# A graph layer's final norm: the root on ScalarE and VectorE, and the heavy row tiles in the middle

## What was changed

The order of the tiles at the end puts the four heavy ones behind the sixteenth light one, and the gathers follow the tiles one by one, the three of a heavy tile together. GpSimd no longer takes the norm's root. ScalarE takes the square root of var + eps (both times the degree) for a group, and VectorE the reciprocal r of it and one Newton step, r * (1.5 - 0.5 * v * r * r), ahead of the shift. In the tile loop, the last tile's first gather is issued ahead of the last degrees.

```diff
@@ -34,6 +34,7 @@
 Z_PAIRS = 8
 U_AHEAD = 2
 S_AHEAD = 12
+FULL_AT = 16
 
 
 def make_plan():
@@ -56,10 +57,9 @@
         visits.append(seen)
     full = [R + v for R, left in todo.items() if left for v in range(2)]
     rest = [R for R in range(TILES) if R not in full]
-    ends = rest + full
-    first = [(R, s) for R in full for s in todo[R // 2 * 2]]
-    late = [(R, NS - 1) for R in rest] + first + [(R, NS - 1) for R in full]
+    ends = rest[:FULL_AT] + full + rest[FULL_AT:]
     lasts = {R: (*todo[R // 2 * 2], NS - 1) for R in ends}
+    late = [(R, s) for R in ends for s in lasts[R]]
     return order, late, visits, ends, lasts
 
 
@@ -143,7 +143,6 @@
     stats = sb("stats", [P, Z_PAIRS, 24])
     root = sb("root", [P, TILES])
     diag = sb("diag", [P, DIAGS, P])
-    assert ENDS == list(range(TILES))
 
     xT_bank, h_even, h_odd, list_bank, *y_banks = [
         ctx.enter_context(nc.psum_tensor(f"s_bank{k}", [P, 512], f32)) for k in range(8)]
@@ -167,7 +166,7 @@
     ring_ld = [sem(f"ring_ld{k}") for k in range(RING)]
     spread_ok, y_ps, acc_ok, u_ok = sem("spread_ok"), sem("y_ps"), sem("acc_ok"), sem("u_ok")
     root_ok, diag_ok = sem("root_ok"), sem("diag_ok")
-    var_ok, rstd_ok, shift_ok, y_ok = sem("var_ok"), sem("rstd_ok"), sem("shift_ok"), sem("y_ok")
+    var_ok, sd_ok, shift_ok, y_ok = sem("var_ok"), sem("sd_ok"), sem("shift_ok"), sem("y_ok")
     stored = [sem(f"stored{k}") for k in range(Z_PAIRS)]
     link, bad_ok, bad_ps, flag_ok = sem("link"), sem("bad_ok"), sem("bad_ps"), sem("flag_ok")
 
@@ -337,14 +336,25 @@
                                              ACT.Identity, bias=stat(k, 20 + v), scale=stat(k, 18 + v))
                 i.then_inc(y_ok, 1)
 
+            def deviations(q):
+                act.wait_ge(var_ok, q + 1)
+                nc.scalar.activation(stat_group(q, 18, 2), stat_group(q, 16, 2), ACT.Sqrt).then_inc(sd_ok, 1)
+
             turned = 0
+            rooted = 0
             for k in range(PAIRS):
                 sums_out(k)
+                if rooted < len(GROUPS_END) and GROUPS_END[rooted][-1] <= k - 1:
+                    deviations(rooted)
+                    rooted += 1
                 for _ in range(2):
                     if GROUPS_END[group_of[turned]][-1] <= k - U_AHEAD:
                         normal(turned)
                         turned += 1
             for k in range(turned, PAIRS):
+                while rooted <= group_of[k]:
+                    deviations(rooted)
+                    rooted += 1
                 normal(k)
 
         @block.tensor
@@ -518,32 +528,19 @@
                 nc.gpsimd.tensor_tensor(root[:, both], deg[:, both], dinv[:, both], ALU.mult).then_inc(root_ok, 1)
 
             for t in range(TILES):
+                if t == TILES - 1:
+                    gather(*GATHERS[t][0])
                 if t % 2 == 1:
                     degrees(t // 2)
-                for R, s in GATHERS[t]:
+                for R, s in GATHERS[t][t == TILES - 1:]:
                     gather(R, s)
                 if t % 2 == 1 and t < TILES - 1:
                     roots(t // 2)
 
-            def finish(q):
-                m = len(GROUPS_END[q])
-                pool.wait_ge(var_ok, q + 1)
-                nc.gpsimd.tensor_tensor(stat_group(q, 18, 2), stat_group(q, 16, 2),
-                                        half_neg[:, 0:2 * m].rearrange("p (k v) -> p k v", v=2),
-                                        ALU.pow).then_inc(rstd_ok, 1)
-
-            ended = 0
-            end_at = {R: max(n for n, g in enumerate(LATE) if g[0] == R) for R in ENDS}
             for n, (R, s) in enumerate(LATE):
                 gather(R, s)
                 if n == 1:
                     roots(PAIRS - 1)
-                while ended < len(GROUPS_END) and end_at[ENDS[2 * GROUPS_END[ended][-1] + 1]] <= n - 10:
-                    finish(ended)
-                    ended += 1
-            while ended < len(GROUPS_END):
-                finish(ended)
-                ended += 1
 
         @block.vector
         def _(dve):
@@ -691,7 +688,12 @@
                 return stat_group(q, 12, 4).rearrange("p k (v t) -> p k v t", t=2)[:, :, :, which]
 
             def shift(q):
-                dve.wait_ge(rstd_ok, q + 1)
+                rstd, low = stat_group(q, 18, 2), stat_group(q, 22, 2)
+                dve.wait_ge(sd_ok, q + 1)
+                then(nc.vector.reciprocal(rstd, rstd))
+                then(nc.vector.scalar_tensor_tensor(low, stat_group(q, 16, 2), -0.5, rstd, ALU.mult, ALU.mult))
+                then(nc.vector.tensor_tensor(low, low, rstd, ALU.mult))
+                then(nc.vector.scalar_tensor_tensor(rstd, low, 1.5, rstd, ALU.add, ALU.mult))
                 nc.vector.scalar_tensor_tensor(stat_group(q, 20, 2), means(q, 0), -1.0, stat_group(q, 18, 2),
                                                ALU.mult, ALU.mult).then_inc(shift_ok, 1)
 
@@ -702,7 +704,7 @@
                 ending(k)
                 q = group_of[k]
                 if k == GROUPS_END[q][-1]:
-                    first, m = GROUPS_END[q][0], len(GROUPS_END[q])
+                    first, m = ENDS[2 * GROUPS_END[q][0]] // 2, len(GROUPS_END[q])
                     nc.vector.scalar_tensor_tensor(
                         stat_group(q, 16, 2),
                         deg[:, 2 * first:2 * (first + m)].rearrange("p (k v) -> p k v", v=2), EPS, means(q, 1),
```

## What the kernel has to compute

```python
A = adj + eye(N)
deg = A.sum(axis=1)
dinv = where(deg > 0, rsqrt(deg), 0)
A = A * dinv[:, None] * dinv[None, :]
h = concatenate([x[:2048] @ weightr, x[2048:] @ weightd])
y = leaky_relu(A @ h + bias, 0.01)
z = x + y
out = (z - mean(z)) / sqrt(var(z) + 1e-5)     # over the 256 channels of a row
```

## Baseline

| what | value |
|---|---|
| median of three runs | 300.05 us (299.18 to 301.87) |
| profiled execution, its own time | 301.91 us |
| profiled execution, span | 300.3 us |
| busy over the span: DVE / ACT / PE / POOL | 240.2 / 186.9 / 175.5 / 129.1 us |
| busy in 250 to 260 us: DVE / ACT / PE / POOL | 9.62 / 4.58 / 6.58 / 8.27 us |
| busy in 270 to 280 us: DVE / ACT / PE / POOL | 3.60 / 2.07 / 2.31 / 7.66 us |
| ScalarE's table loads in the whole span | 1, of 1.283 us, at its start |

### One profiled run, no edit

How to read it: one execution, slowest core, us unless ns; L and a number is a source line. 1 busy time by engine, 2 the same in 40 slices (tenths; PEclk the granted TensorE clock), 3 DMA queues, 4 the chain that set the end, 5 groups by cost and what they waited for, 6 DMA issues and landing times.

```text
span 300.3 us, 3064 instructions
## 1 busy us (share of the span) xinstructions
PE 175.5 (58%) x722; PEld 136.7 (46%) x722; DVE 240.2 (80%) x535; ACT 186.9 (62%) x241; POOL 129.1 (43%) x175
## 2 busy tenths in 40 slices
PE   1415515425337993549339959699898866530930
PEld 0313414324225883338228748586665544320820
DVE  1798499899989989949998996999479499994150
ACT  2457876876788877897865767798712254442051
POOL 6010101101246510510616674747677888888110
PEclk9999977576556999758957997979799999995685
DMA  6999999999999999999999999995333355555112
GB/s 230 406 414 425 413 414 422 410 418 415 403 414 411 399 415 411 411 407 416 364 372 417 406 405 404 402 400 182 89 104 107 87 186 161 153 178 161 35 70 75
DMA packets 32331, 93.18 MB, mean 310 GB/s; under 512 B 4019, under 2 KB 16950, under 8 KB 32310
## 3 DMA queue, kind: packets, MB, share of 16 engines
q1 hardware_dynamic: 23094, 76.16, 63.6%
q0 software_dynamic: 4608, 12.59, 13.9%
q10 hardware_dynamic: 4608, 4.20, 4.1%
HBM read 84.54 MB, written 8.39 MB: 310 GB/s over the span
## 4 chain that ended last, share of the span: by engine, by line
DMA 27%; DVE 27%; PE 13%; issue 12%; ACT 8%; POOL 6%; SPq 2%; ACTq 2%; DVEq 0%
DMA s_raw<-in_adj_dram 25%; DVE s_found L568 13%; ACT s_junk L306 5%; PE s_bank L419 5%; PE s_bank L371 4%; POOL s_ring L494 4%; DVE s_spread L617 3%; PE s_bank L407 3%; DMA s_ring<-rows,s_lane_idx 2%; DVE s_raw L677 2%; DVE s_stats L681 2%; SPq L239 2%; DVE s_raw L674 2%; POOL s_stats L531 1%; ACTq L279 1%
## 5 line engine op out<-in xcount | busy, mean ns | idle before, releaser
L568 DVE FIND_INDEX8 s_found<-s_ones,s_raw 128x8 uint32<-128x1416 f32 (+1 forms) x96 | 150.8, 1582 | 0.0
L306 ACT ACTIVATE s_junk<-s_raw 128x4120 bf16<-128x4120 f32 x31 | 112.9, 3641 | 39.9 <-DMA s_raw<-in_adj_dram 39.8
L494 POOL DMA_INDIRECT s_ring<-rows,s_lane_idx x96 | 95.0, 989 | 31.3 <-issue 22.7
L371 PE MATMUL s_bank<-s_weights,s_x_cols 128*128 128x256 f32 x128 | 50.5, 563 | 67.1 <-ACT s_x_cols L266 44.9
L419 PE MATMUL s_bank<-s_ring,s_spread 128*128 128x256 f32 x192 | 61.7, 417 | 24.2 <-DMA s_ring<-rows,s_lane_idx 22.5
L371 PEld LDWEIGHTS s_bank<-s_weights,s_x_cols 128*128 128x128 f32 x128 | 35.1, 286 | 76.7 <-issue 64.9
L407 PE MATMUL s_bank<-s_acc,s_ident 128*128 128x256 f32 x160 | 52.5, 412 | 6.4 <-ACT s_acc L322 6.4
L419 PEld LDWEIGHTS s_bank<-s_ring,s_spread 128*128 128x128 f32 x192 | 36.9, 204 | 39.3 <-issue 15.5
L502 POOL TENSOR_SCALAR s_deg<-s_sums 128x2 f32<-128x2 f32 x15 | 3.7, 245 | 115.0 <-ACT s_junk L306 115.0
L407 PEld LDWEIGHTS s_bank<-s_acc,s_ident 128*128 128x128 f32 x160 | 32.0, 207 | 11.3 <-ACT s_acc L322 6.9
L336 ACT ACTIVATE s_raw<-s_raw,s_stats 128x256 f32<-128x256 f32 x32 | 16.7, 590 | 24.0 <-DVE s_stats L695 24.0
(11 more groups left out here) (68 smaller groups left out, 141.9 us busy)
## 6 DMA issues: line engine op xcount, KB each, us to landing
s_raw<-in_adj_dram SPq DMA_DIRECT2D x64, 704.0 KB, 11.5
s_raw<-in_adj_dram SPq DMA_DIRECT2D x32, 640.0 KB, 9.6
s_x_all<-in_x_dram SPq DMA_DIRECT2D x8, 512.0 KB, 10.8
rows<-s_acc ACTq DMA_DIRECT2D x32, 128.0 KB, 7.2
out_dram<-s_raw SPq DMA_DIRECT2D x16, 256.0 KB, 2.6
s_ring<-rows,s_lane_idx POOLq DMA_INDIRECT x96, 4.1
s_weights<-in_L_gnn_weightr_dram SPq DMA_DIRECT2D x1, 256.0 KB, 8.4
s_weights<-in_L_gnn_weightd_dram SPq DMA_DIRECT2D x1, 256.0 KB, 14.3
```

Of the source, the lines that this page charges most:

```text
L306: nc.scalar.activation(junk[:, :], raw[:, t % RAW, :], ACT.Abs, accum_out=sums[:, t:t + 1]).then_inc(sum_ok, 1)
L371: i = nc.tensor.matmul(h_banks[m % 2][:, v * C:(v + 1) * C], x_cols[:, m % 2, v * KC + k, :], weights[:, side, k, :], start=(k == 0), stop ...
L494: nc.gpsimd.indirect_dma_start(rows, None, tables[s], bass.IndirectOffsetOnAxis(ap=lane_idx[:, R * NS + s:R * NS + s + 1], axis=0)).then_i ...
L568: return nc.vector.max_index(found[:, t // BATCH % 2, t % BATCH, s, :], ones[:, 0:K], seg_cols(t, s, K))
```

## A guess before measuring

It took GpSimd's gather queue and a nearly full VectorE as two limits: gathers, TensorE and tail ending at 283.5 us, VectorE's remaining work at 284.5. Adding 1.5 us for waits gave 286 us, range 281 to 294.

## Measured

Change in run time: -2.4%.

The changed kernel takes 293.07 us in the median of six runs (292.76 to 294.82), the kernel before 300.43 us in the six beside them. The ratio is 0.976, with a 95% interval of 0.9728 to 0.9793: 2.4% faster, about 7.4 us. The likeliest case of the prediction was 286 us, 14 us of gain: the direction was right, and half of the gain did not come.

A forecast was written before the change was run, and what follows sets the result against it.

The forecast's parts named there:

- The likeliest case of the prediction: Whole kernel: 286 us, range 281 to 294, with chance 0.88 for faster by over 1%.
- this work in its sum, at 7 us: VectorE: four operations added to each of nine groups, about 0.75 us a group, 7 us in all.
- The step that failed: VectorE's last third: from 238.5 us, nine pairs at 3.2 us, Newton steps and heavy tiles' builds end near 275 us.
- 9.5 us behind that: After VectorE's pairs: the last 9 us and 0.5 us more, ending at 284.5 us.
- 1.5 us for waits: Between the two sides: 1.5 us added for waits because their limits nearly meet, giving 286 us.
- pair 7 of 16: VectorE: the final work beginning at 239.21 us was taken as pair 7's, that at 259.95 as pair 13's.
- The other side: GpSimd's gathers, then TensorE: without seven pows the last gather lands near 268.5, not 277.7 us; end at 283.5 us.
- the prediction's own tail: End of the gather side: 12.4 us after ScalarE's copy out, plus 0.5 us for the root's replacement operations.
- the fall from 10.2 us of TensorE: Behind the last gather: two light tiles coming last need some 2 us of TensorE in place of 10.2.
- Each group's four operations: VectorE: four added operations with the link between them, about 0.75 us a group.
- The feared table load at every root: ScalarE: table loads to the root and back, 2 us times nine, 302 us; chance 0.04 for slower by over 1%.

## Looking back

### Why the prediction was right in direction and half wrong in size

**The main cause.** The kernel became faster because the norm's root left GpSimd's in-order queue. With the new order of tiles and the root still on GpSimd it took 297.45 us, with the same order and the root moved, which is the changed kernel, 293.07 us; with the root moved and the old order 294.32 us, against 300.4 to 300.7 before. What went away with the root is waiting: from its first pair to its last shift VectorE waited 16.9 us before, 14.4 us with the new order alone, 1.7 with the new root alone and 2.7 with both. In GpSimd's queue the pows had delayed the gathers: two gathers with a pow (1.08 us) between them began 2.19 to 2.76 us apart, most others 1.25 us, so that 52 gathers took 77.7 us and after the change 69.3. And VectorE had waited for pows stuck behind gathers, 4.05 us at one of them; with the new order alone such a wait reached 5.30 us. The early first gather of the last tile was not run by itself; both kernels with one part of the change have it, and VectorE's first pair began no sooner there (225.79 and 225.34 us) than before (225.31).

**What limits the gain.** The reciprocal and the Newton step went to VectorE, which after the change is the engine that sets the end: 57.9 us of work there where it had 50.2. Of 14.2 us of waits that went away, 7.7 were filled with new work. That VectorE's work is what counts is shown by the kernel with a second Newton step, three more operations of 0.6 us together in each of nine groups: it took 298.09 against 293.07 us, and VectorE's stretch in it was 3.4 us longer. The prediction had this work in its sum, at 7 us, so this is not what made it too hopeful.

**The step that failed: how many pairs VectorE still had to do.** The prediction let VectorE's work run from 238.5 us through nine pairs of 3.2 us, 5.6 us of Newton steps and 2 us for the heavy tiles to near 275 us, put 9.5 us behind that, and so had this side end at 284.5 us; with 1.5 us for waits that was its 286, where the span came to 292.2 and the time to 293.07. It took the pair that VectorE begins at 239.21 us for pair 7 of 16. It was the fourth (pair 3, behind those of 225.31, 228.65 and 231.95 us), and thirteen were to go. In the changed kernel the last pair's work on VectorE ended at 282.29 us and not near 275: the thirteen pairs from the fourth on took 46.5 us (235.78 to 282.29) where the sum had 36.4 for nine. They began 2.7 us sooner than its 238.5; the rest, over 7 us, is the miss. How it came to the number 7 is not on record. The pow just ahead of that pair, at 237.2 us, was the first of nine; it came late because it stood behind gathers, not because six pairs were done.

Counted rightly with the rows of the kernel before: eleven pairs took 34.9 us (239.13 to 274.07), and the last two 2.9 us each, so VectorE's pairs alone would end near 279.9 us; less the 4.05 us that it waited for that first pow, plus 0.79 us for each of the eight groups whose root comes before that point, 282.2 us. That this meets the measured 282.29 so closely is in part luck: the changed kernel's first pair began 1.8 us sooner, and VectorE waited 1.6 us for the heavy tiles' sums, and neither is in the count. Two smaller terms were off as well. Behind the last pair the way from the statistics to the shift took 1.69 us where it had taken 0.81 (predicted 0.5 us more). And the sum ran in the trace's time, whose span is some 1.5 us shorter than the execution (292.2 to 293.74 us); the prediction had nothing for that, only 1.5 us for waits.

**The other side was mis-anchored, without harm.** The prediction had the last gather land at 277.7 us before the change and at 268.5 after it. That is 9.2 us, and 9.8 were measured, but only 8.4 of them came from the pows; the rest is the earlier start. The landing that it read was that of the fourth gather from the end; the last was issued at 278.3. After the change the last is issued at 268.5, and TensorE is done near 273.4. By the prediction's own tail (12.4 + 0.5 us) this side would end near 286.3 us, not 283.5 (its own terms give 283.4); since VectorE was later, it did not matter.

**Heavy tiles in the middle.** The prediction counted the fall from 10.2 us of TensorE behind the last gathers to some 2 us as a part of the gain. It did take place, but with the old order and the new root VectorE needs until 279 us for the pairs ahead, and the heavy tiles then keep it waiting for 0.56 us only. What the order is worth on top of the root is within the uncertainty of the runs (0.978 against 0.976 of the time before).

**What held.** Each group's four operations took 0.79 us (predicted 0.75). The feared table load at every root did not come: ScalarE's instructions in time in the changed kernel show one load ahead of the first root, and the copy that follows runs without another (start, us, engine, line, operation, names, shapes, count, wait).

```profile
228.16 0.59 ACT L330 COPY s_raw<-s_bank 128x512 f32<-128x512 f32 x1 [1.39 <-PE s_bank L429]
228.77 1.28 ACT L341 ACT_TABLE_LOAD   x1
230.06 0.21 ACT L341 ACTIVATE s_stats<-s_stats 128x4 f32<-128x4 f32 x1
230.75 0.59 ACT L330 COPY s_raw<-s_bank 128x512 f32<-128x512 f32 x1 [0.48 <-PE s_bank L429]
```

The Trainium skill, page "ScalarE: Activation LUTs", section "Table sets: the hidden batching unit", says that cheap functions such as copy and identity are in every set of tables. By that, copies between square roots need no switch, and this trace agrees: nine square roots with copies and scalings (Identity) between them, and one load of 1.283 us ahead of the first.

### What to carry to other kernels

When work is taken from one engine's queue and given to another, cost the receiving queue by a full count: list its remaining units from the trace one by one, add the new operations, subtract the waits that go away, and only then look which queue ends last. A number of an item read off the critical chain is not that count, since the chain leaves out what was not on it. And look at a short operation in the in-order queue of an engine that issues gathers from both sides, for what it delays and for what delays it: here the seven pows ahead of the last gather put it off by 8.4 us, and VectorE waited 5.2 us for pows besides.

### What was not expected of the hardware

The root itself is far cheaper on ScalarE than on GpSimd: 0.205 us for a square root of 128x4 values where GpSimd's pow took 1.082, so that with the four VectorE operations (0.79 us) the root of four columns costs about the same, on engines that are not issuing gathers. For the groups of two columns it is longer: 0.19 us for the square root and 0.79 us, where the pow took 0.70. And the switch to the square root's table cost only the load: the copy ahead of it ended at 228.75 us, the load ran from 228.77 to 230.05, and the root began at 230.06.
